# Numbering of neighbours in fewer steps, and a shorter loading sequence for the gather loops

### What does this kernel compute?

```python
h = relu(layernorm(x)); x = x + (inv_deg * (adj @ h + beta * h)) @ kernel + bias            # layer 0, dense
h = relu(layernorm(x)); x = x + softmax(where(adj != 0, adj * score, -1e30)) @ h            # layer 1
h = relu(layernorm(x)); x = x + relu(concat([h, adj @ h]) @ W.T + b)                        # layer 2
h = relu(layernorm(x)); x = x + transformer_conv(h, adj, ...)                               # layer 3, 4 heads
```

### Which lines change?

`place` takes the exclusive prefix and the mark for absent nodes from TensorE: `tri` holds -1 on and below the diagonal and 0 above instead of 0 and 1, and a second matmul with `away` (-2N on the diagonal) is added into the same accumulation. Four VectorE operations go, and the rest is put in six steps with a wait after each instead of sixteen. `code(last, 0)` stands ahead of `list_quarters(before, 3)` and `lists(before, 2)`. In the gather loops the block of zeros stands behind the own blocks, so one register value is used both for the own adjacency block and for the own rows; in layer 1 the own adjacency is counted on `own_full`.

```diff
             def place(nb):
-                link = Link(dve, link_i, 16, nb)
+                link = Link(dve, link_i, 6, nb)
                 dve.wait_ge(place_done, nb + 1)
-                before, of_tile = (ps[:, 5, 128 * n + 128:128 * n + 256] for n in range(2))
+                above, of_tile = (ps[:, 5, 128 * n + 128:128 * n + 256] for n in range(2))
+                nc.vector.tensor_copy(last_end[:, :], ends[:, bass.ds(nb * TB, 1)])
                 link(nc.vector.tensor_tensor_scan(flat(run), flat(gate), of_tile, 0.0, ALU.mult, ALU.add))
-                link(nc.vector.tensor_tensor(flat(pos), flat(run), of_tile, ALU.subtract))
-                nc.vector.tensor_tensor(flat(pos), flat(pos), before, ALU.add).then_inc(place_read, 1)
-                dve.wait_ge(place_read, nb + 2)
-                link(nc.vector.scalar_tensor_tensor(flat(pos), flat(flag), -2.0 * N, flat(pos), ALU.mult, ALU.add))
-                link(nc.vector.tensor_scalar(flat(posi), flat(pos), 2.0 * N, None, ALU.add))
-                link(nc.vector.tensor_scalar(flat(sloti), flat(posi), P - 1, None, ALU.bitwise_and))
-                link(nc.vector.tensor_copy(flat(slot), flat(sloti)))
-                link(nc.vector.tensor_scalar(flat(sloti), flat(posi), 7, None, ALU.logical_shift_right))
-                link(nc.vector.tensor_copy(flat(chunk), flat(sloti)))
-                link(nc.vector.tensor_tensor(more[:, :, :], ..., ALU.is_gt))
+                nc.vector.scalar_tensor_tensor(flat(posi), flat(run), 2.0 * N, above, ALU.add, ALU.add).then_inc(place_read, 1)
+                nc.vector.tensor_tensor(more[:, :, :], ..., ALU.is_gt)
                 link(nc.vector.tensor_tensor(present_of(nb), ..., ALU.is_gt))
+                nc.vector.tensor_scalar(flat(sloti), flat(posi), P - 1, None, ALU.bitwise_and)
+                nc.vector.tensor_scalar(flat(chunki), flat(posi), 7, None, ALU.logical_shift_right)
                 link(nc.vector.tensor_reduce(quads[:, :], more[:, :, :], AX.X, ALU.add))
-                link(nc.vector.tensor_scalar(quads[:, :], quads[:, :], 1.0, None, ALU.max))
-                link(nc.vector.tensor_copy(last_end[:, :], ends[:, bass.ds(nb * TB, 1)]))
+                nc.vector.tensor_copy(flat(slot), flat(sloti))
+                nc.vector.tensor_copy(flat(chunk), flat(chunki))
                 link(nc.vector.tensor_tensor_scan(ends4[:, :], ...))
...
             def block0(nb, last, before):
                 if last is not None:
                     place(last)
+                    code(last, 0)
                 if before is not None:
                     list_quarters(before, 3)
                     lists(before, 2)
                 if last is not None:
-                    code(last, 0)
                     update(last)
...
             def places(nb):     # TensorE
-                mm(ps[:, 5, 128:256], tri[:, :], flags, start=True, stop=True)
+                mm(ps[:, 5, 128:256], tri[:, :], flags, start=True, stop=False)
+                mm(ps[:, 5, 128:256], away[:, :], flags, start=False, stop=True)
...
         def adj_loaded(eng, k, g, turns=None):
-            alone = 2
+            alone = {1: 1, 3: 2}[k]
...
                 def load(g):    # SyncE
-                    block = quad_value(sp, quad_own, q, T)
-                    sp.dma_start(ac[:, b, GC, :], adj_rows[bass.ds(block * P + ZERO_ROW, P), :]).then_inc(ac_full[k][b], 16)
+                    t = own_tile(g)
+                    sp.dma_start(ac[:, b, GC, :], adj_rows[bass.ds(t * P + OWN_ROW, P), :]).then_inc(
+                        own_full[b] if k == 1 else ac_full[k][b], 16)
+                    return t

-                def load_own(g):
+                def load_own(g, t=None):
                     rows, table = tables_of(k)
-                    t = quad_value(sp, quad_row, g.q + begin, T - 1)
-                    own = table[0:N, :].rearrange("(p m) f -> p m f", p=P)[:, bass.ds(t, 1), :]
-                    sp.dma_start(rows[:, g.b, GC, :], own.rearrange("p m f -> p (m f)")).then_inc(
+                    t = own_tile(g) if t is None else t
+                    of_tile = table[bass.ds(t, N), :].rearrange("(p m) f -> p m f", p=P)[:, 0, :]
+                    sp.dma_start(rows[:, g.b, GC, :], of_tile).then_inc(
                         ac_full[k][g.b] if k == 2 else own_full[g.b], 16)
```

More of the change, by code:

```diff
@@ L56 @@
 FLAT = QUADS + TURN + NBUF
-ZERO_ROW = NB * P * T * TB
+OWN_ROW = NB * P * T * TB
+ZERO_ROW = OWN_ROW + T * P
 DB = 3
@@ L120, in build @@
         tri = sb("tri", [P, P], BF16)
+        away = sb("away", [P, P], BF16)
         ones_b = sb("ones_b", [P, P], BF16)
@@ L136, in build @@
         flag = sb("flag", [P, TB, T], BF16)
-        pos = sb("pos", [P, TB, T])
         run = sb("run", [P, TB, T])
@@ L143, in build @@
         sloti = sb("sloti", [P, TB, T], I32)
+        chunki = sb("chunki", [P, TB, T], I32)
         slot = sb("slot", [P, TB, T], F16)
@@ L164, in build @@
         quad_first = sb("quad_first", [P, 3 * P])
-        quad_row = sb("quad_row", [P, 3 * P], I32)
         quad_own = sb("quad_own", [P, 3 * P], I32)
@@ L450, in adj_loaded @@
                 loads = (alone + 1) * (g.turn + 1) - n
-            done = 3 * loads_of_layer_1(g, turns) - n if k == 3 else 0
+            done = 2 * loads_of_layer_1(g, turns) - n if k == 3 else 0
             eng.wait_ge(ac_full[k][g.b], 16 * loads + 16 * done)
@@ L459, in own_loaded @@
             if k != 2:
-                done = 16 * loads_of_layer_1(g, turns) if k == 3 else 0
-                eng.wait_ge(own_full[g.b], 16 * (g.turn + 1) + done)
+                done = 32 * loads_of_layer_1(g, turns) if k == 3 else 0
+                eng.wait_ge(own_full[g.b], (32 if k == 1 else 16) * (g.turn + 1) + done)
         def tables_of(k):
@@ L586, in load, with own_tile @@
                                  .rearrange("p (c n) -> p c n", c=GC)).then_inc(ac_full[k][b], 16)
-                    block = quad_value(sp, quad_own, q, T)
-                    sp.dma_start(ac[:, b, GC, :], adj_rows[bass.ds(block * P + ZERO_ROW, P), :]).then_inc(ac_full[k][b], 16)
-                def load_own(g):
+                    t = own_tile(g)
+                    sp.dma_start(ac[:, b, GC, :], adj_rows[bass.ds(t * P + OWN_ROW, P), :]).then_inc(
+                        own_full[b] if k == 1 else ac_full[k][b], 16)
+                    return t
+                def own_tile(g):
+                    return quad_value(sp, quad_own, g.q + begin, T)
+                def load_own(g, t=None):
                     rows, table = tables_of(k)
-                    t = quad_value(sp, quad_row, g.q + begin, T - 1)
-                    own = table[0:N, :].rearrange("(p m) f -> p m f", p=P)[:, bass.ds(t, 1), :]
-                    sp.dma_start(rows[:, g.b, GC, :], own.rearrange("p m f -> p (m f)")).then_inc(
+                    t = own_tile(g) if t is None else t
+                    of_tile = table[bass.ds(t, N), :].rearrange("(p m) f -> p m f", p=P)[:, 0, :]
+                    sp.dma_start(rows[:, g.b, GC, :], of_tile).then_inc(
                         ac_full[k][g.b] if k == 2 else own_full[g.b], 16)
@@ L618, in step @@
                         load_index(ahead)
-                    load(ahead)
+                    t = load(ahead)
                     if k == 1:
@@ L623, in step @@
                     settle(sp)
-                    load_own(ahead)
+                    load_own(ahead, t)
                     if k == 1:
@@ L702, in _ @@
             nc.gpsimd.memset(ones_b[:, :], 1.0).then_inc(iotas, 1)
-            nc.gpsimd.memset(tri[:, :], 1.0).then_inc(iotas, 1)
+            nc.gpsimd.memset(tri[:, :], 0.0).then_inc(iotas, 1)
+            nc.gpsimd.memset(away[:, :], 0.0).then_inc(iotas, 1)
             nc.gpsimd.memset(gate[:, :, :], 1.0).then_inc(iotas, 1)
             nc.gpsimd.memset(other[:, :, :], 1.0).then_inc(iotas, 1)
-            pool.wait_ge(iotas, 13)
+            pool.wait_ge(iotas, 14)
             nc.gpsimd.affine_select(out=other[:, :, :], in_=other[:, :, :], compare_op=ALU.not_equal, fill=0.0,
@@ L709, in _ @@
             nc.gpsimd.memset(gate[:, :, 0:1], 0.0).then_inc(iotas, 1)
-            nc.gpsimd.affine_select(out=tri[:, :], in_=tri[:, :], compare_op=ALU.is_gt, fill=0.0,
+            nc.gpsimd.memset(iota_j[:, :, 0:1], -1.0).then_inc(iotas, 1)
+            nc.gpsimd.affine_select(out=tri[:, :], in_=tri[:, :], compare_op=ALU.is_gt, fill=-1.0,
                                     base=0, pattern=[[1, P]], channel_multiplier=-1).then_inc(iotas, 1)
+            nc.gpsimd.affine_select(out=away[:, :], in_=away[:, :], compare_op=ALU.not_equal, fill=-2.0 * N,
+                                    base=0, pattern=[[-1, P]], channel_multiplier=1).then_inc(iotas, 1)
             nc.gpsimd.memset(ident[:, :], 0.0).then_inc(cst, 1)
@@ L1154, in place @@
-                link(nc.vector.tensor_scalar(flat(sloti), flat(posi), P - 1, None, ALU.bitwise_and))
```

(23 more changed lines are left out.)

### Where does the old version spend its time?

How to read it: one execution, slowest core, us unless ns; L and a number is a source line. 1 busy time by engine, 2 the same in 40 slices (tenths; PEclk the granted TensorE clock), 3 DMA queues, 4 the chain that set the end, 5 groups by cost and what they waited for, 6 DMA issues and landing times.

```text
span 1225.7 us, 25898 instructions
## 1 busy us (share of the span) xinstructions
PE 900.3 (73%) x5760; PEld 571.4 (47%) x5760; DVE 836.4 (68%) x2262; ACT 687.6 (56%) x3070; POOL 501.8 (41%) x523
## 2 busy tenths in 40 slices
PE   4979888999999542666665629998685778788860
PEld 2536445464554320555555525555453555555540
DVE  7387869888898775666655574112554888888888
ACT  5999785977879040443333324000363888887762
POOL 3003766343254416455544410666214444444430
PEclk9988988989989766676766559999796999999995
DMA  9556756465461106454444446993323444444421
GB/s 362 179 206 236 254 202 214 173 235 217 178 240 34 52 22 208 114 130 129 130 109 112 116 175 219 386 362 109 100 103 110 120 124 117 124 119 115 116 84 69
DMA packets 109356, 196.20 MB, mean 160 GB/s; under 512 B 21152, under 2 KB 93088, under 8 KB 103488
## 3 DMA queue, kind: packets, MB, share of 16 engines
q1 hardware_dynamic: 84368, 74.10, 18.9%
q10 hardware_dynamic: 8448, 82.99, 17.4%
q0 software_dynamic: 16432, 37.97, 11.9%
HBM read 166.17 MB, written 25.97 MB: 157 GB/s over the span
## 4 chain that ended last, share of the span: by engine, by line
PE 31%; DVE 28%; issue 20%; SPq 6%; another core or an unknown queue 4%; ACT 3%; DVEq 3%; DMA 1%; POOL 0%; ACTq 0%; POOLq 0%
PE ps L1922 5%; DVE work L1257 5%; PE ps L1868 4%; PE ps L1913 3%; PE ps L1843 3%; DVE work L1258 3%; DVE work L1567 2%; SPq L471 2%; PE ps L1932 2%; PE ps L1712 2%; DVE work L1184 2%; PE ps L1708 2%; PE ps L1827 1%; DVE work L1179 1%
## 5 line engine op out<-in xcount | busy, mean ns | idle before, releaser
L926 ACT ACTIVATE unread<-work 128x128 bf16<-128x128 f32 x1024 | 300.7, 295 | 17.1 <-issue 6.9
L1759 PE MATMUL ps<-work,h_wide 128*128 128x512 f32 x512 | 243.3, 631 | 16.9 <-ACT h_wide L838 16.9
L926 ACT ACTIVATION_READ_ACCUMULATOR unread<-work 128x1 f32 x1024 | 191.6, 187 | 0.1
L745 POOL DMA_INDIRECT work<-in_adj_rows,adj_stage x120 | 146.2, 1218 | 59.0 <-issue 33.3
L1759 PEld LDWEIGHTS ps<-work,h_wide 128*128 128x128 f32 x512 | 102.6, 206 | 140.4 <-issue 138.6
L787 POOL DMA_INDIRECT work<-h_table,stage x105 | 100.1, 954 | 130.2 <-DMA h_table<-h_wide 53.1
L787 POOL DMA_INDIRECT work<-kv_table,node_flat x93 | 89.1, 958 | 124.3 <-PE ps L1932 79.8
L1567 DVE CUSTOM_DVE_ANT_0 work<-ps,work 128x512 f32<-128x512 f32 x168 | 116.2, 747 | 22.8 <-PE ps L1913 10.2
L1922 PE MATMUL ps<-ident,work 128*128 128x128 f32 x648 | 96.1, 282 | 45.4 <-issue 31.6
L1019 ACT ACTIVATE work<-work 128x512 f32<-128x512 f32 x165 | 117.1, 712 | 14.1 <-DVE work L1576 8.7
L787 POOL DMA_INDIRECT work<-h_table,node_flat x93 | 88.3, 949 | 79.3 <-PE ps L1843 45.1
(11 more groups left out here) (229 smaller groups left out, 1686.5 us busy)
## 6 DMA issues: line engine op xcount, KB each, us to landing
work<-in_adj_rows ACTq DMA_DIRECT2D x38, 2048.0 KB
work<-adj_table SPq DMA_DIRECT2D x66, 192.0 KB
work<-in_adj_rows SPq DMA_DIRECT2D x6, 2048.0 KB
mask_table<-work SPq DMA_DIRECT2D x43, 128.0 KB
work<-mask_table SPq DMA_DIRECT2D x43, 128.0 KB
work<-kv_table SPq DMA_DIRECT2D x43, 128.0 KB
adj_table<-work SPq DMA_DIRECT2D x42, 128.0 KB
work<-in_adj_rows SPq DMA_DIRECT2D x66, 64.0 KB
```

Source lines behind the costliest of these rows:

```text
L745: nc.gpsimd.indirect_dma_start(out=ag[:, h, c, :], out_offset=None, in_=adj_rows, in_offset=bass.IndirectOffsetOnAxis(ap=adj_stage[:, h // ...
L926: ins = nc.scalar.activation(unread[:, m % (MQ // 2) * TB + t, :], ring[:, q, m, t * P:(t + 1) * P], ACT.Abs, accum_out=seen[:, b, t, q * ...
L1759: ins = mm(ps[:, 0, :], h_sb[:, q * MQ + m, :], ring[:, q, m, :], start=(q + m == 0), stop=False)
```

### How fast was the old version?

| what | value |
|---|---|
| time, median of 3 (lowest, highest) | 1227.35 us (1214.66, 1230.98) |
| the profiled execution: time, span | 1227.46 us, 1225.7 us |
| busy over the span: TensorE, VectorE, ScalarE, GpSimd | 900.3, 836.4, 687.6, 501.8 us |
| first layer, 145 to 180 us: TensorE, VectorE busy | 32.82, 22.52 us of 35 |
| first layer, 180 to 215 us: TensorE, VectorE busy | 27.00, 32.38 us of 35 |
| layer 1, 430 to 590 us: TensorE, VectorE, GpSimd busy | 85.85, 101.22, 76.31 us of 160 |
| granted TensorE clock, 145 to 180 us; 430 to 590 us | 0.90; 0.66 |

### Faster or slower?

The edit saved 2.6% of the run time.

| kernel | median (lowest to highest) | ratio to the kernel before, 95% interval |
|---|---|---|
| before | 1227.09 us (1214.66 to 1230.98) | |
| changed | 1191.55 us (1185.32 to 1201.07) | 0.974 (0.9693 to 0.9787) |
| changed, repeated in a later comparison | 1203.04 us (1195.54 to 1208.52), before there 1226.84 us | 0.9811 (0.9771 to 0.9851) |

A forecast was written before the change was run, and what follows sets the result against it. The prediction took VectorE's chain to bound the first layer until TensorE holds the block. It summed 10 us for the place and 8 us for the gather loops to 18 us, forecasting 1209 us, range 1194 to 1223.

The forecast's parts named there:

- What bounds the first layer: First layer: almost all of the chain at 180 to 225 us is VectorE or its issue, until TensorE holds the block.
- The size of a place: Each of eight blocks: four operations (about 1.0 us) and ten waits (0.1 us each) go, 2.1 to 2.5 us less.
- Ten microseconds for the place: First layer: 17 to 20 us saved on VectorE, only 10 us counted, as TensorE's load leaves about 2 us in 35.
- The order of `code`: First layer, VectorE's order of calls: the prediction gave it no term and no size.
- Eight microseconds for the gather loops: Layer 1: gather starts ahead of the own block, fewer GpSimd and VectorE waits, 8 us; layers 2 and 3 nothing to speak of.
- The other side: Earlier gathers and loads crowd adjacency queues, TensorE gets less clock: all lost plus 5 us, 1232 us; over 2% slower 0.03.

### Why was the prediction right in direction and wrong in its main step?

The main cause of the gain is the order on VectorE: the first one-hot matrices of a block (`code`) now come before the copy of the last block's fourth list, for which VectorE has to wait on TensorE. With this order alone undone, the changed kernel took 1230.42 us against 1231.31 us for the kernel before on the same chip, ratio 0.9995 (0.9959 to 1.0032). With that order alone changed, the kernel before went from 1226.50 to 1209.13 us. In the old order the two engines waited for each other in turn: VectorE 18.3 us in front of the copy, with the matrices still to make, and TensorE 26.1 us for the matrices. In the new order it was 7.7 and 6.5 us, and the first layer took 364.9 us instead of 389.7. Six pairs of profiles differ in the order alone, and in all of them the first layer is shorter with the new one, by 12.5 to 20.3 us. Most of it fell in the second and third block: the two together took 109.0 us before, 102.7 to 109.8 us in every kernel with the old order, and 94.1 to 98.9 us in every kernel with the new one. The order does not account for the whole of the first measurement: with it undone the profile also has a layer 2 that is 9.3 us longer, and that has no cause here.

Step by step:

- **What bounds the first layer.** The prediction took VectorE's chain as what a shorter place shortens, until TensorE holds the block. The bound by TensorE was right for about half of the middle blocks with the new order, which take 47.1 to 47.3 us with TensorE busy for 44.4 to 46.2; all of them lie between 45.5 and 50.4 us. That VectorE has to wait for TensorE right behind a place was not looked at, though a place that ends sooner then only waits longer: with the new place as the only change the wait in front of the copy went from 18.3 to 32.6 us and the kernel took 1223.61 against 1226.50 us, ratio 1.0042 (0.9995 to 1.0088).
- **The size of a place.** Forecast 2.1 to 2.5 us less in each; it was 3.1 us (6.45 to 3.34). The term was too small in the waits: 0.1 us was counted for each, but putting eight of them back made a place 1.88 us longer, 0.23 us each, and eleven went instead of the ten counted.
- **Ten microseconds for the place.** This term failed in the time: with the new order in both kernels, old and new place took 1204.49 and 1203.04 us, and with the old order in both 1226.50 and 1223.61 us, so 1.4 and 2.9 us stand in its place. In the first layer alone it was about right: in six pairs of profiles that differ in the place alone, that layer is 6.6 to 10.4 us shorter with the new one. What follows it is 1.7 to 13.8 us longer in the same pairs; whether the new place causes that or it is the scatter of single executions stays open.
- **The order of `code`.** This is the step that failed most: the order stood in the diff, had no term in the sum at all, and gave 17.4 us as the only change. With it the gain of 35.5 us in the first comparison was twice the 18 us of the sum, and the time, 1191.55 us, lay below the range of 1194 to 1223 us. The repeat, 1203.04 us, lies inside it.
- **Eight microseconds for the gather loops.** About right in size, 7.2 us by the medians with and without it on one chip, though the intervals of the two ratios overlap (0.9771 to 0.9851 and 0.9823 to 0.9906). The reason was only in part the one given: layer 1 got about 3 us shorter, and the rest lies on the way into layers 2 and 3, which the prediction held to give nothing. VectorE's wait for gathered rows in layer 1 did fall, to 0.9 to 4.9 us in every profile with this part against 7.3 to 11.0 us without. The term was held down because each engine was said to have almost a full period of about 4.5 us of work in a group; the trace of the kernel before has 5.3 us from group to group, with TensorE busy for 3.3, VectorE for 3.2 and GpSimd for 2.7 us of them. GpSimd's wait of 16.8 us for own adjacency blocks became one for the adjacency, 4.4 us in one profile of the changed kernel and 17.2 us in the other.
- **The other side.** Nothing was given back by the clock in the first layer: the middle blocks have a granted clock of 0.92 to 0.96 in the two profiles of the changed kernel and 0.90 to 0.93 before. Layer 2 took 82 to 94 us in profiles of kernels whose code for it differs in the gather part alone, and that scatter, as large as the place's term, remains without a cause.

The sum of 18 us thus had the right sign, left out the term that was the largest, and took its own largest term from a part of the change that hardly reached the time; that the repeat came within 6 us of 1209 is in part luck, as terms that were missing and too large offset each other. Its likeliest outcome was within 2%, with 0.69; the first comparison gave a ratio of 0.974, the repeat 0.9811. Of the 18.3 us that VectorE waited in front of the copy before, 8.9 us, in two blocks, lie behind the end of the list by TensorE's rows. What held the copy there, and for 11 us in the kernel with the order undone, stays open. So the gain of the order is shown, but how much of it comes from filling a wait for a late list, and how much from making the matrices before that delay, is not.

### What carries over to other kernels?

When two engines feed each other through in-order queues, look first at what stands in a queue behind a wait and does not need it: moving one call ahead of a wait gave 17.4 us, and the 3.1 us taken out of each of eight numberings gave 1.4 and 2.9. Before counting an operation's time as gain, follow its engine to the next wait and ask whether that wait ends sooner as well. And give every hunk of a diff a term in the sum, a mere reordering too.

### What did the runs show of the hardware that was not expected?

A wait between two short VectorE operations costs more than the gap in a timeline suggests. The two independent 128x128 integer operations in a place start 0.33 us apart with a wait between them and 0.14 us apart without, though each is shown with 0.22 or 0.23 us either way. The Trainium skill, page "VectorE: DVE Perf Modes", section "The DRAIN you can't avoid", tells of eight copies that took 13.88 us with a semaphore after each as well as after the last alone, and says that "the semaphore costs nothing extra here". For operations this small the measurement here differs and decides: the same place, the copy ahead of its scan counted in, took 5.22 us with fourteen waits and 3.34 us with six.

The copy of a list came 7.1 us (kernel before, in the third block) and 11.0 us (changed kernel with the order undone) behind the end that TensorE's rows give for that list, where it otherwise mostly comes 0.04 to 0.1 us behind. All four kernels with the old order have this in the third block, by 5.6 to 11.0 us, none of the seven with the new one; with the gather loops' part as the only change the list had even ended, at 167.62 us, before VectorE came to the copy at 168.13 us, and the copy still started only at 176.74 us. The Trainium skill, page "Perfetto Trace Analysis", section "Summary: the profiler window per engine type", lists TensorE's end as an estimate, which no run here can weigh against other causes. An 8 KB transfer of the instruction queue lies inside both waits, at 174.22 and 173.04 us; with the new place as the only change a wait of 8.4 us at the same copy ended at 171.66 us, ahead of such a transfer at 172.36 us, so nothing here ties the two together.
